# Deeper buffering of the decay rows in an adaLN Mamba2 block: four slots, exponentials in place, a fourth projection bank, loads ordered ahead of stores

## What was changed

The exponentials are written over the sums: the two buffers of `sums` and the two of `M` become four slots for both, and the load of a unit waits until `diagonal` has read the unit four before it. In the SyncE queue the load of unit v + 4 moves ahead of the store and the loads of scales, and the first four loads are issued together ahead of the early stores of decays. ScalarE's exponentials of a unit, all in slots 2 and 3 before, are spread: three heads in slot 0, the wide instruction in slot 1, three heads in slot 2, two in slot 3. The bank that held the transposed sums (`DB`) becomes the fourth bank for projections, so that a projection waits for the tile three before it and not two; the second turn of the sums moves to the bank `XT` and one slot ahead of the turn of the ends. The zeroing of a small operand moves ahead in GpSimd's list, with its semaphore merged into another (not shown), as are the `% 3` of the banks in the other functions, which become `% 4`.

```diff
-        s.A, s.DB, s.XT, s.GB = (s.bank[4], s.bank[5], s.bank[0]), s.bank[1], s.bank[2], s.bank[3]
+        s.A, s.XT, s.GB = (s.bank[4], s.bank[5], s.bank[0], s.bank[1]), s.bank[2], s.bank[3]
...
+    LESS_BANK = (s.bank[1], s.XT)
+
...
-                s.DB[:, i * P:(i + 1) * P].rearrange("p (q g h) -> p g q h", q=2, g=GP))
+                LESS_BANK[pb][:, i * P:(i + 1) * P].rearrange("p (q g h) -> p g q h", q=2, g=GP))
...
-            ins = pe.transpose(s.DB[:, i * P:(i + 1) * P], s.chain[:, pb, 3, i * P:(i + 1) * P], s.ident[:, :])
+            ins = pe.transpose(LESS_BANK[pb][:, i * P:(i + 1) * P], s.chain[:, pb, 3, i * P:(i + 1) * P], s.ident[:, :])
...
+
+        def decays_of(u):
+
+            return (s.T, M)[u % 4 // 2][:, u % 2, :, :]
+
...
-        rl_ready, ea_ready, wraw_ready = ([sem(f"{n}{i}") for i in range(2)] for n in ("rl_ready", "ea_ready", "wraw_ready"))
+        ea_ready, wraw_ready = ([sem(f"{n}{i}") for i in range(2)] for n in ("ea_ready", "wraw_ready"))
+        rl_ready = [sem(f"rl_ready{i}") for i in range(4)]
...
-                    sp.dma_start(s.T[Q * c:Q * c + Q, u % 2, :, :].rearrange("p q n -> p (q n)"),
-                                 row.broadcast_to([Q, 2 * HG * Q])).then_inc(rl_ready[u % 2], 16)
+                    sp.dma_start(decays_of(u)[Q * c:Q * c + Q, :, :].rearrange("p q n -> p (q n)"),
+                                 row.broadcast_to([Q, 2 * HG * Q])).then_inc(rl_ready[u % 4], 16)
...
             start.store_sums(sp, 0)
-            load_decays(0)
-            load_decays(1)
+            sp.wait_ge(start.ln_n, 12)
+            for u in range(4):
+                load_decays(u)
             start.store_decays(sp, 0)
...
             for v in range(-2, NU):
                 n, i = v // UPS, v % UPS
+                if v >= 0 and v + 4 < NU:
+
+                    sp.wait_ge(yd_done, v + 1)
+                    load_decays(v + 4)
                 if v >= 0 and i == 0:
                     if n > 0:
                         store(n - 1)
                     if n < LAST:
                         load_scales(n + 1)
-                if v + 4 < NU:
-
-                    sp.wait_ge(exp_done, 2 * (v + 2) + 2)
-                    load_decays(v + 4)
...
-            sp.wait_ge(exp_done, 2 * NU)
+            sp.wait_ge(yd_done, NU - 2)
...
-                    wait(pe, silu_done, k - 2)
+                    if k == 3:
+                        pe.wait_ge(start.h_act, 13)
+                    wait(pe, silu_done, k - 3)
...
-                    ins = pe.matmul(A[k % 3][:, :], w[:, t, kc, :], h[:, n % NB, kc, :], start=(m == 0), stop=(m == 11))
+                    ins = pe.matmul(A[k % 4][:, :], w[:, t, kc, :], h[:, n % NB, kc, :], start=(m == 0), stop=(m == 11))
...
-                                                M[half, u % 2, q, h * Q:(h + 1) * Q], start=(e == 0), stop=(e == 1))
+                                                decays_of(u)[half, q, h * Q:(h + 1) * Q], start=(e == 0), stop=(e == 1))
                 ins.then_inc(yd_done, 1)
...
+                        if v == 4:
+                            pe.wait_ge(start.le_ev, 2 * UPS)
...
+                    if (v, sl) == (3, 3):
+                        pe.wait_ge(xp_done, u + 1)
                         start.less_turn(pe, 1)
...
-            def exponent_of_heads(u):
+                act.activation(A[k % 4][:, :], cv[:, k % 3, :], ACT.Tanh).then_inc(tanh_done, 1)
+
+            def exponent_of_heads(u, first, last):
 
                 gp, b, i = u // (NB * UPS), u // UPS % NB, u % UPS
-                act.wait_ge(rl_ready[u % 2], 32 * (u // 2 + 1))
-                act.wait_ge(start.le_ev, UPS if b < 2 and gp == 0 else 2 * UPS)
-                wait(act, yd_done, u - 1)
-                for h in range(HG):
-                    cols = slice(h * Q, h * Q + Q)
-                    ins = act.activation(M[:, u % 2, 0, cols], s.T[:, u % 2, 0, cols], ACT.Exp, bias=s.less[:, gp, b, i, h:h + 1])
-                ins.then_inc(exp_done, 1)
+                if first == 0:
+                    act.wait_ge(rl_ready[u % 4], 32 * (u // 4 + 1))
+                    act.wait_ge(start.le_ev, UPS if b < 2 and gp == 0 else 2 * UPS)
+                for h in range(first, last):
+                    own = decays_of(u)[:, 0, h * Q:h * Q + Q]
+                    ins = act.activation(own, own, ACT.Exp, bias=s.less[:, gp, b, i, h:h + 1])
+                if last == HG:
+                    ins.then_inc(exp_done, 1)
 
             def exponent(u):
                 act.wait_ge(taken, u + 1)
-                wait(act, yd_done, u - 1)
-                act.activation(M[:, u % 2, 1, :], s.T[:, u % 2, 1, :], ACT.Exp).then_inc(exp_done, 1)
+                own = decays_of(u)[:, 1, :]
+                act.activation(own, own, ACT.Exp).then_inc(exp_done, 1)
...
+                    if (v, sl) == (4, 0):
                         start.less_copy(act)
                     for k in due(slot, {t: 1 for t in range(NT)}):
                         linear(k)
                     if sl == 2 and u < NU:
                         spread(u)
-                        exponent_of_heads(u)
                     if sl == 3 and u < NU:
-                        exponent(u)
                         copy_b(u)
                     for k in due(slot, TANH_LAG):
                         tanh(k)
+                    if u < NU:
+                        if sl == 1:
+                            exponent(u)
+                        else:
+                            exponent_of_heads(u, *((0, 3), None, (3, 6), (6, 8))[sl])
...
-                dve.wait_ge(exp_done, 2 * u + q + 1)
+                dve.wait_ge(exp_done, 2 * u + 2)
                 dve.wait_ge(mask_done, u + 1)
-                m = M[:, u % 2, q, :].rearrange("p (h s) -> p h s", s=Q)
+                m = decays_of(u)[:, q, :].rearrange("p (h s) -> p h s", s=Q)
...
-                sums = s.T[:, u % 2, 1, :].rearrange("p (h s) -> p h s", s=Q)
+                sums = decays_of(u)[:, 1, :].rearrange("p (h s) -> p h s", s=Q)
...
-    OB, TB, FB = s.A[0:2], (s.A[2], s.DB), (s.XT, s.GB)
+    OB, TB, FB = s.A[0:2], s.A[2:4], (s.XT, s.GB)
```

More of the change, by code:

```diff
@@ L237, in first_part @@
         d_scr, d_dd, h_lo, w_pool, zeroed, we_ev, le_ev, konst)
+    start.ln_n = ln_n
     start.w_act, start.h_act, start.wt_pe, start.sec_pe, start.a_pe, start.d_gate, start.gpc_half = w_act, h_act, wt_pe, sec_pe, a_pe, d_gate, gpc_half
@@ L394, in gpsimd @@
         pool.memset(s.ident[:, :], 0.0).then_inc(konst, 1)
-        pool.wait_ge(konst, 2)
+        pool.memset(scT[:, :, :], 0.0).then_inc(konst, 1)
+        pool.wait_ge(konst, 3)
         pool.affine_select(out=s.ident[:, :], in_=s.ident[:, :], compare_op=ALU.not_equal, fill=1.0,
                            base=0, pattern=[[-1, P]], channel_multiplier=1).then_inc(konst, 1)
-        pool.memset(scT[:, :, :], 0.0).then_inc(zero_sc, 1)
         def triangle():
             pool.memset(s.tri[:, :], 1.0).then_inc(konst, 1)
-            pool.wait_ge(konst, 4)
+            pool.wait_ge(konst, 5)
             for c in range(2):
@@ L414, in chunk_starts @@
                 pool.memset(chunk_on[pb], 1.0).then_inc(konst, 1)
-                pool.wait_ge(konst, 8)
+                pool.wait_ge(konst, 9)
             pool.affine_select(out=cmv, in_=cmv, compare_op=ALU.not_equal, fill=0.0,
@@ L442, in gpsimd @@
         triangle()
-        pool.wait_ge(konst, 6)
+        pool.wait_ge(konst, 7)
         roots(0)
@@ L489, in vector @@
         dve.wait_ge(cond_step, 3)
-        dve.wait_ge(zero_sc, 1)
+        dve.wait_ge(konst, 3)
         dve.tensor_scalar(scT[:, :, 0:NB], MOD[:, 0:KC * NB].rearrange("p (k b) -> p k b", k=KC),
@@ L605, in sums @@
         plv = pl.rearrange("p (c q) -> p c q", q=Q)
-        dve.wait_ge(konst, 7 if pb == 0 else 9)
+        dve.wait_ge(konst, 8 if pb == 0 else 10)
         chained(dve, pb, A_DT)
@@ L806, in tensor @@
         pe.wait_ge(cond_step, 2)
-        pe.wait_ge(konst, 3)
+        pe.wait_ge(konst, 4)
         for k in range(KC):
@@ L1016, in main_part @@
         s.Xp = Xp
[L1017 removed]
+        A, XT, GB, YS = s.A, s.XT, s.GB, s.pair
         cd_ready = [sem(f"cd_ready{i}") for i in range(2)]
[L1020 removed]
+        ea_ready, wraw_ready = ([sem(f"{n}{i}") for i in range(2)] for n in ("ea_ready", "wraw_ready"))
+        rl_ready = [sem(f"rl_ready{i}") for i in range(4)]
         dd_ready = sem("dd_ready")
@@ L1315, in alpha @@
             def alpha():
-                pe.wait_ge(ones_ready, 1)
+                pe.wait_ge(start.zeroed, 2)
                 pe.wait_ge(s.w_diag, 4)
@@ L1371, in linear @@
                 scale, bias = (s.gpc[:, gp, o + KS - 1:o + KS], s.gpc[:, gp, o + KS:o + KS + 1]) if t < 4 else (0.5, s.gpc[:, gp, 16 + t:17 + t])
-                act.activation(cv[:, k % 3, :], A[k % 3][:, :], ACT.Identity, scale=scale, bias=bias).then_inc(lin_done, 1)
```

(17 more changed lines are left out.)

3 lines of the change are left out of this document (removed).

## What the kernel has to compute

```python
xBCzA = jnp.einsum('bld,ed->ble', input_, in_proj_w)
xBC = silu(causal_conv(xBCzA[..., :CONV_DIM]) + conv1d_bias)      # convolution of 4 taps
dt = jax.nn.softplus(xBCzA[..., CONV_DIM + D_INNER:])
A_cum = jnp.cumsum(A, axis=-1)                                    # A = -dt, inside a chunk
Lm = jnp.exp(segsum(A))                                           # exp(A_cum[s] - A_cum[z]), lower half
Y_diag = jnp.einsum('bcshn,bczhn,bhcsz,bczhp->bcshp', Cm, Bm, Lm, X)
# states are carried from chunk to chunk and give Y_off
y = (Y_diag + Y_off + D * x_in) * silu(z + z_bias)
out = jnp.einsum('bld,ed->ble', y, out_proj_w)
x = x + ga * out
x = x + gb * (layernorm(x) * (1 + cb) + sb) @ binarized(weight).T + bias     # second half, in short
```

## The kernel as it stood

| | value |
|---|---|
| median of three runs | 701.07 us (697.28 to 701.3) |
| the profiled execution, its own time | 695.72 us |
| its span | 694.0 us |
| mean granted TensorE clock | 0.96 of full speed |
| TensorE busy | 602.4 us (87%) |
| VectorE busy | 521.4 us (75%) |
| ScalarE busy | 464.1 us (67%) |
| GpSimd busy | 417.0 us (60%) |
| share of the chain that ended last | TensorE 32%, ScalarE 15%, DMA 14%, VectorE 13%, issue 9%, GpSimd 8%, the SyncE queue 7% |

### Its profile

How to read it: one execution, slowest core, us unless ns; L and a number is a source line. 1 busy time by engine, 2 the same in 40 slices (tenths; PEclk the granted TensorE clock), 3 DMA queues, 4 the chain that set the end, 5 groups by cost and what they waited for, 6 DMA issues and landing times.

```text
span 694.0 us, 21456 instructions
## 1 busy us (share of the span) xinstructions
PE 602.4 (87%) x8225; PEld 468.9 (68%) x8225; DVE 521.4 (75%) x991; ACT 464.1 (67%) x1290; POOL 417.0 (60%) x474
## 2 busy tenths in 40 slices
PE   3698888839899999999989999879987799999996
PEld 2565666627677777777767777667765577888884
DVE  6798798927788788787888888667786356786866
ACT  1896666628768677778676876857786625666555
POOL 2885225337666574776665865656786647667652
PEclk9899989979999999999999999998997899999999
DMA  8846233554753565655455497453646854354311
GB/s 281 252 134 170 73 96 92 138 147 122 186 154 93 156 182 137 147 145 153 138 140 155 135 221 192 126 138 108 167 131 152 220 186 122 122 152 149 125 46 62
DMA packets 64414, 101.48 MB, mean 146 GB/s; under 512 B 12884, under 2 KB 30324, under 8 KB 63800
## 3 DMA queue, kind: packets, MB, share of 16 engines
q1 hardware_dynamic: 64312, 100.11, 52.3%
HBM read 85.91 MB, written 14.18 MB: 144 GB/s over the span
## 4 chain that ended last, share of the span: by engine, by line
PE 32%; ACT 15%; DMA 14%; DVE 13%; issue 9%; POOL 8%; SPq 7%; DVEq 0%; POOLq 0%; ACTq 0%
PE bank L2010 11%; DMA sums<-a_scratch 10%; PE bank L1224 10%; ACT m_M L1389 6%; DVE m_cv L1481 5%; PE bank L2041 3%; POOL m_t L1653 2%; ACT m_cv L1372 2%; PE pair L1282 2%; SPq L1097 2%; DMA m_dd<-dd_scratch 2%; POOL h_lo L423 1%; DMA p_wa_raw<-in_L_attn_in_proj_w_dram 1%; SPq L1091 1%; SPq L1723 1%
## 5 line engine op out<-in xcount | busy, mean ns | idle before, releaser
L1224 PE MATMUL bank<-h_hi,w_hi 128*128 128x512 f32 x384 | 172.9, 450 | 11.6 <-DVE m_xs L1502 11.5
L1481 DVE SCALAR_TENSOR_TENSOR m_cv<-bank,gpc,m_cv 128x511 f32<-128x511 f32 (+2 forms) x192 | 143.4, 747 | 29.4 <-ACT m_cv L1372 24.8
L1224 PE MATMUL bank<-h_lo,w_hi 128*128 128x512 f32 x384 | 155.6, 405 | 1.0 <-issue 1.0
L1224 PE MATMUL bank<-h_hi,w_lo 128*128 128x512 f32 x384 | 155.8, 406 | 0.0
L1389 ACT ACTIVATE m_M<-sums,less 128x64 f32<-128x64 f32 x512 | 129.0, 339 | 21.8 <-DMA sums<-a_scratch 21.6
L1372 ACT ACTIVATE m_cv<-bank,gpc 128x512 f32<-128x512 f32 x96 | 71.3, 743 | 60.2 <-PE bank L1224 60.2
L1669 POOL TENSOR_TENSOR sums<-sums,less 128x512 f32<-128x512 f32 x64 | 67.0, 1046 | 66.0 <-DMA sums<-a_scratch 65.9
L1224 PEld LDWEIGHTS bank<-h_hi,w_hi 128*128 128x128 f32 x384 | 75.0, 195 | 34.6 <-issue 8.1
L1628 POOL TENSOR_TENSOR m_S<-m_S,m_cd 128x128 f32<-128x128 f32 x96 | 40.3, 420 | 84.1 <-DVE m_S L1552 45.3
L1224 PEld LDWEIGHTS bank<-h_hi,w_lo 128*128 128x128 f32 x384 | 75.1, 195 | 17.6
L1519 DVE SCALAR_TENSOR_TENSOR m_M<-m_M,pair 128x512 f32<-128x512 f32 x128 | 82.2, 683 | 2.1 <-DVE pair L1511 0.5
(11 more groups left out here) (174 smaller groups left out, 1259.5 us busy)
## 6 DMA issues: line engine op xcount, KB each, us to landing
sums<-a_scratch SPq DMA_DIRECT2D x128, 256.0 KB, 4.9
m_ea<-ea_scratch SPq DMA_DIRECT2D x32, 256.0 KB
m_dd<-dd_scratch SPq DMA_DIRECT2D x32, 256.0 KB
y_scratch<-m_t SPq DMA_DIRECT2D x16, 512.0 KB, 3.6
h_lo_place<-y_scratch SPq DMA_DIRECT2D x16, 512.0 KB, 4.6
p_wm<-in_L_wmod_dram SPq DMA_DIRECT2D x6, 1024.0 KB, 7.2
m_wraw<-in_L_attn_in_proj_w_dram SPq DMA_DIRECT2D x18, 256.0 KB, 5.5
w_lo_place<-in_L_attn_input__dram SPq DMA_DIRECT2D x16, 256.0 KB, 5.0
```

Source lines behind the costliest of these rows:

```text
L1224: ins = pe.matmul(A[k % 3][:, :], w[:, t, kc, :], h[:, n % NB, kc, :], start=(m == 0), stop=(m == 11))
L1481: ins = dve.scalar_tensor_tensor(out=cv[:, k % 3, lag:], in0=A[k % 3][:, 0:L - lag], scalar=s.gpc[:, gp, o:o + 1], in1=cv[:, k % 3, lag:], ...
```

## Forecast, written ahead of the run

TensorE was taken as nearly the bound where the change acts, with starved stretches elsewhere. Gains of 6 (160 to 400 us), 10 plus 4 for clock (400 to 560) and 6 (120 to 160) make 26, taken as 23: 678 us, range 664 to 692.

## Timing with the edit

Run time went down by 4.8%.

The kernel after took 666.37 us (median of four runs, 664.48 to 669.51) against 700.88 us before (four runs, 697.28 to 701.3). The ratio is 0.9523, with a 95% interval of 0.9475 to 0.9571. Run again later beside three of the experiments, it took 665.46 us against 695.18 us for the kernel before, ratio 0.9608 (0.9534 to 0.9682). Times are medians of all executions, while ratios leave out the executions in which the same kernel ran over 1.5% above its fastest, so a ratio can differ a little from the quotient of two medians.

What follows compares the result with a forecast made beforehand.

Steps and rivals of the forecast that it cites:

- the short lead: Loads of rows of sums wait for exponentials only two units back; GpSimd waited 65.9 us for them, ScalarE 21.6.
- the place behind the store: At a step's first unit, the load of rows of sums also stands behind a store; no separate size given.
- about one more unit, which is some 7.5 us: Extra time the change gives each load of sums, more than ScalarE's longest wait of 7.3 us; waits should leave the path.
- smooth the rest but remove no work: Spread exponentials and fourth bank, given no gain of their own in the sum.
- 26 us became 23: Whole kernel: expected gains make 26 us; new short waits on VectorE take a few back, leaving 23.
- The early stretch: From 120 to 160 us: loads of skips go out one wait earlier, gaining 6 us, less some clock.
- The middle: From 160 to 400 us: three windows hold 18 idle us of TensorE, of which 6 are gained.
- The stretch from 400 to 560: Two windows with 22.4 idle us of TensorE should near 6.1 each, gaining 10, plus 4 for the clock.
- The 3 us that new waits were to take back: New short waits on VectorE, busy 79% of the good window, take a few us back: 26 becomes 23.
- The 4 us for the clock: From 400 to 560 us: fewer gaps lift the granted clock of 0.94 and 0.91, regaining 4 of about 10 us.
- The slower way: Two extra early unit loads delay decays and scales, and the queue holds later loads back: about 710 us; chance of slower 0.05.

Runs made afterwards that it cites:

- three of the experiments: The order alone in the kernel before (683.02 us); the whole change without the longer lead (673.53 us); the whole change without the fourth bank's use (666.15 us).
- the loads alone: The change with spread and fourth bank undone, keeping four slots, exponentials in place and early loads ahead of the stores: 676.13 us, ratio 0.9742 to the kernel before.

## Afterwards

### Why the prediction was right in its total, and where its reasons missed

The forecast was 678 us with a range of 664 to 692; the kernel took 666.37 us. Direction and range held, and the gain of 34.5 us (29.7 us when it was run again) was larger than the forecast 23. That the loads of rows were late, and that their landing was on the path, was right. That the total came so near is in part luck: the forecast took all of its gain from the loads, and they brought 18 to 22 us of it, while the spread of the exponentials, which it put at nothing, brought about 9.

**The main cause.** The kernel's 128 loads of rows of sums are issued from one queue in program order, and at the first unit of each step (the loop has 64 units, four to a step) such a load stood behind the store of the last step's output, which waits for GpSimd. With nothing but this order changed, in the kernel before with its two buffers, it took 683.02 us against 695.18 (ratio 0.9849, so 10 to 12 us), and ScalarE's 21.8 us of idle time ahead of the heads' exponentials went to 0. With everything of the change but this order, it took 698.14 us against 697.98: no gain at all. Next come the longer lead of the loads with about 8 us and the spread of the exponentials with about 9. All of these sizes were measured with the loads ahead of the store.

**The step that failed: which part frees the path.** The prediction named both the short lead (a load waits for the exponentials only two units back) and the place behind the store, but gave the credit to the lead: "about one more unit, which is some 7.5 us", more than the longest wait. The runs show the reverse. Counted from the start of the scan's diagonal matmuls four units earlier, the load of a step's first unit was issued after 11.3 us in the kernel before and still after 11.2 us with the longer lead behind the store, because the queue itself was held: it waited 156.5 us in all for GpSimd at the store, up to 15.2 us at a time. With the order alone it was 7.5 us, and in the kernel after 0.9 us. The other loads left 5 us earlier by the lead (2.4 us after that start and not 7.3), but ScalarE's waits for landings, 21.6 us before and 49.6 us with the lead and the spread behind the store, lie at the first unit's load. Ahead of the store the lead brought about 8 us (673.53 us without it, 665.46 with it). The profiles put that at the two ends of the loop: units 0 to 8 took 75.7 us without the lead and 67.7 with it, and units 52 to 63 took 83.7 and 76.2. In the first stretch it is mainly unit 7, 19.5 us without the lead and 11.7 with it, where GpSimd waits for the load of the skips: 16.9 us in all without the lead, 6.7 with it.

**The step that was mis-sized: the spread.** The prediction said that spread and bank "smooth the rest but remove no work" and let new waits eat them up (26 us became 23). The spread was worth about 9 us. In one comparison the order alone took 683.02 us, and order, spread and bank without the longer lead 673.53 us, with no overlap of their times; with the lead it was 676.13 us with neither spread nor bank, 674.81 us with the bank and no spread, and 666.15 with the spread and no bank. Moving exponentials, each slightly longer (342 to 349 ns for one instead of 339), took 7% of the chain off ScalarE (14% without the spread, 7% with it) and halved its idle time before the convolution's first function (57.9 to 26.1 us). The trace of before held the hint: ScalarE was busy 67% of the span and waited 60.2 us for TensorE there, yet its exponentials were 6% of the chain. An engine that idles in one slot and is on the critical chain in another has its work in the wrong slots.

**The bank.** That it would remove little was right. The two runs with the spread and either three or four banks in use took 666.15 and 665.46 us. TensorE's waits for VectorE ahead of projections, 8.5 us with three banks, vanished with it, but it waited instead at the diagonal's matmuls for VectorE's products (10.9 + 7.8 us after the change, against 8.9 + 1.1 with three banks). So the wait moved on to the next point where TensorE needs VectorE, and nothing was gained.

**The terms by stage.** The early stretch was given 6 us and brought 8.8 in the profiles (units 0 to 8), for the reason given: the load of the skips left 8 us earlier. The middle was given 6 and brought 8.9 (units 8 to 44), but not by the loads: there the order alone took off 2.6 us (252.3 to 249.7) and the loads with order and lead 0.7, and it was the spread that took off the rest. The stretch from 400 to 560 was given 14, including 4 for the clock, and brought 13.6 (units 44 to 63), of which order and lead without the spread gave 11.6. The 3 us that new waits were to take back were looked for on VectorE; they came on ScalarE, which waits 34.8 us for GpSimd's additions (3.5 before). What they cost was not measured. The 4 us for the clock are not shown as a cause: units 52 to 63 took 84.3 us before at a granted clock of 0.92, 79.5 with the loads alone at 0.91, and 76.2 and 75.8 in two profiles of the change at 1.00 and 0.95. So a good half of the gain there came with no higher clock, and the full clock brought nothing that shows over 0.95.

**The slower way** (four loads at the start hold back the early stores) is not seen: unit 0 began at 85.3 us and not at 83.7, but with the order alone, which has no such loads, it began at 85.7.

**What stays open.** In units 8 to 52 the kernel without the lead ran in 293.4 us and the whole change in 302.5, so the long lead costs something in the middle while it pays at the ends. The traces show where: unit 44 took 12.8 us and not 6.6. In the middle of its diagonal matmuls TensorE stood still for 3.70 us in which it waited for nothing that the profile shows, and ran at the lower of its two granted clock levels just behind, where six matmuls of a projection took 2.86 us and not 1.4:

```profile
397.12 3.70 issue
402.52 2.86 PE bank L1234 x6
```

The second profile of the change has 3.71 us at the same place, and the other three kernels with the longer lead ahead of the store 2.8 to 3.4 us; without the longer lead no stop of this kind lay in unit 44, and the longest in units 8 to 52 was 1.5 us. Shorter ones of the change (1.2 to 1.9 us) lie in units 10, 11 and 28. At three of these four places the trace has a transfer of 16 KB on the DMA queue that the profile names "instruction", begun between 1.2 us before the stop and 0.5 us into it (at 397.6 us for the longest). This would fit program code that arrived late, but no run tests it. Also open is what the lead or the spread alone would do behind the store, since only both together were run there. The lead kept its gain at the ends even so (68.4 us and 79.2 us against 76.5 and 84.3), and the loss lies in the middle (323.9 us against 316.9), in the third units of the steps.

### What to carry to other kernels

Before giving a load more buffers, look at the issuing queue's own waits: if an entry ahead of the load waits for a slow engine (here 94.0 us at the store), move the load ahead of it first, which is one edit and needs no memory. The parts of a change needn't add up: with the right order the lead and the spread gave some 8 and 9 us, and without it the two together gave nothing, so each part should be undone alone as well as done alone. Where an engine idles in some slots and is on the chain in others, spreading its work can pay with no instruction removed; here it was worth over 1%. Adding up the units by their place in a repeating step shows at once which part of a change acts where.

### What the runs showed that was not expected

The queue and GpSimd can hold each other up. With the spread and the lead but the loads behind the store, GpSimd's function before the store ended at 311.14 us, the store left at 311.17 and the load of rows behind it at 312.97, and at 321.2 us GpSimd had waited 3.14 us for just these rows:

```profile
318.05 3.10 issue
321.20 1.05 POOL sums L1688
```

Over the whole span GpSimd waits 58.5 us for such landings there, no more than the 65.9 of before; what grew is ScalarE's waits, 49.6 us from 21.6. Asking for the same data two slots earlier made the stall larger, since the load that was late could not leave earlier.
